# A fused condition and expert kernel on one core: its lead reordered, with eleven unread matmuls in TensorE's waits

## The chip, the cores and the metric

The kernel runs on one core of a Trainium2 chip. The time is the device time of one execution in microseconds, median of three runs. Beside it stands one execution taken by the profiler, whose trace gives the rows below. Engines are named as in the trace: PE is TensorE's matmul, PEld its weight load, DVE is VectorE, ACT is ScalarE, POOL is GpSimd, SP the engine that issues most DMAs. A "q" behind the name is that engine's instruction queue, where DMA issues and register work stand.

## What is computed

```python
selected_W = W[cat_ids];  selected_b = b[cat_ids]          # 64 of 32 matrices, 256 x 256
h = einsum('bti,bio->bto', x, selected_W) + selected_b[:, None, :]   # x: (64, 64, 256) f32
logits = einsum('btd,ed->bte', h, gate_w)                  # 8 experts
top_val, top_idx = top_k(logits, 2);  top_w = softmax(top_val)
y_all = einsum('btd,edm->btem', h, We)                     # We: (8, 256, 256)
out = x + sum over the two experts of y_all[top_idx] * top_w
```

## The kernel before

The 4096 tokens form 32 tiles of 128 tokens, a tile being two batch entries with a 256 x 256 matrix each. Tiles are worked in pairs (G = 2), 16 pairs. In the lead the first two tiles go one by one: a "step" 0 and 1 are tiles 0 and 1, and step n from 2 on is the pair n - 1. So step 2 is the second pair (tiles 2 and 3), step 4 is the fourth.

For each step PE does **turn** (transposes of x, L484), ACT copies them to `x_turn`, PE does **cond** (the product with the selected matrices, L497, 8 matmul records for a tile), ACT copies to `h_tok`, PE does **back** (transposes, L509), DVE adds the bias into `h_f` (`cond_sum`, L349), ACT rounds it to `h_hi` (`h_high`, L271), and POOL forms the rest `h_lo` (L233); for step 0 DVE does that (`first_low`, L357). From the fifth pair on x comes already blocked by DMA (`x_blk`) and DVE turns it.

**experts** (L528) multiplies a tile with the gate and the eight experts in five banks: bank 0 holds the gate's logits and expert 0 (264 columns), banks 1 to 3 two experts each (512 columns), bank 4 one (256 columns). Each bank takes six matmuls, since float32 is made of high and low parts (`we_hi`, `we_lo`; `h_hi`, `h_lo`). In the lead ACT makes `we_hi` of each bank as its weights land (`we_high`, L284), and DVE makes `we_lo` (`we_low`, L423). DVE finds the two best experts (`top_values`, L364, to `weights`, L399; ACT's `exp_second`, L278, between them) and then adds the eight experts in turn (`add_expert`, L416).

The order of work is written out by hand, one list for each engine. An engine takes its instructions in order, so one that waits on a semaphore holds up all behind it. PE's list for tile 0 ends in bank 3, bank 0 of tile 1, bank 4, then cond of step 2, then turn of step 3. Bank 0 of tile 1 waits until DVE has added expert 0 of tile 0, since both use the same PSUM bank.

SP issues the DMAs in one list too: x tiles, the matrices of a pair (four of 256 KB, each behind a register load of its category number, L157 and L158), the expert weights, x blocks and, once a tile's eight adds are done, its output. Matrix buffers are three deep by pairs, so pair 4's matrices (`load_group(3)`) go where pair 1's were. ACT issues three small DMAs, then one matrix of tile 0 (L246) and expert 0's weights (L248).

Of the kernel before, what the change touches and what calls it, by code (L numbers as in the profile page):

```python
# [10 lines left out]
ACT = mybir.ActivationFunctionType  # L11

P = 128
# [8 lines left out]
def build(nc, x, cat, W, bias, gate, We, out):  # L22
# [20 lines left out]
    with ctx:  # L43
        def sb(name, shape, dt=F32):
            return ctx.enter_context(nc.sbuf_tensor(name, shape, dt))
# [4 lines left out]
        def sem(name):  # L50
            return ctx.enter_context(nc.semaphore(name))

        ident = sb("ident", [P, P])
        iota_e = sb("iota_e", [P, E])
        iota_c = sb("iota_c", [C, 1])
# [86 lines left out]
        def whole(g):  # L142

            return g + G
# [94 lines left out]
        @block.scalar  # L239
        def _(act):  # L240
            act.dma_start(cats_all[:], cat.partition_broadcast(C)).then_inc(small_in, 16)
            act.dma_start(bias_sb[:], bias).then_inc(small_in, 16)
            act.dma_start(gate_sb[:], gate).then_inc(small_in, 16)
            act.wait_ge(cats_in, 16)
            c = act.value_load(cats[0:1, 1:2], min_val=0, max_val=C - 1)
            act.dma_start(w_sb[:, 0, 0, 1], W[bass.ds(c, 1)].rearrange("a (k p) o -> p (a k) o", p=P)  # L246
                          ).then_inc(w_in[0][0], 16)
            act.dma_start(we_f[:, :, 0:D], We[0].rearrange("(k p) m -> p k m", p=P)).then_inc(we_in[0], 16)  # L248

            def x_copy(step):  # L250
                g, t = tiles_of(step)
                act.wait_ge(turned, step + 1)
                if step >= G:
                    act.wait_ge(conded, whole(g - 1))
                nc.scalar.activation(x_turn[:, :, t].rearrange("p k g t -> p g k t"), ps_turn[:, t], ACT.Copy).then_inc(xturn_ok, 1)  # L255

            def h_copy(step):
                g, t = tiles_of(step)
                act.wait_ge(conded, step + 1)
                if step >= G:  # L260
                    act.wait_ge(backed, whole(g - 1))
                nc.scalar.activation(h_tok[:, t], ps_cond[:, t], ACT.Copy).then_inc(htok_ok, 1)  # L262

            def h_high(step):
                g, t = tiles_of(step)
                j = g % 2
                act.wait_ge(hf_ok, step + 1)
                if g >= 2:
                    act.wait_ge(banked, (g - 1) * G * (BANKS - 1))
                    act.wait_ge(hlo_ok, whole(g - 2))  # L270
                nc.scalar.activation(h_hi[:, j, t], h_f[:, t], ACT.Copy).then_inc(hhi_ok, 1)  # L271

            def exp_second(u):
                j = u % RING
                act.wait_ge(top_ok, u + 1)
                if u >= RING:
                    act.wait_ge(wt_ok, u - RING + 1)
                nc.scalar.activation(ex[:, j], top[:, j, 0:1], ACT.Exp, bias=top[:, j, 1:2],  # L278
                                     scale=-1.0).then_inc(ex_ok, 1)

            def we_high(n):
                act.wait_ge(we_in[n], 16 * len(EXPERTS[n]))
                cols = slice(EXPERTS[n][0] * D, (EXPERTS[n][-1] + 1) * D)
                nc.scalar.activation(we_hi[:, :, E + cols.start:E + cols.stop], we_f[:, :, cols],  # L284
                                     ACT.Copy).then_inc(wehi_ok, 1)

            x_copy(0)
            act.wait_ge(pre_pe, 1)
            nc.scalar.activation(gate_f[:], ps_exp[1][:, 0:K * E].rearrange("p (k e) -> p k e", k=K),
                                 ACT.Copy).then_inc(pre_copied, 1)  # L290
            act.wait_ge(pre_copied, 1)
            nc.scalar.activation(we_hi[:, :, 0:E], gate_f[:], ACT.Copy).then_inc(gatehi_ok, 1)
            act.wait_ge(pre_pe, 2)
            nc.scalar.activation(bias_t[:].rearrange("p n k b -> p k n b"),
                                 ps_exp[0][:, 0:K * B].rearrange("p (k n b) -> p k n b", k=K, b=BT),
                                 ACT.Copy).then_inc(pre_copied, 1)
            x_copy(1)
            we_high(0)
            we_high(1)
            h_copy(0)  # L300
            h_high(0)
            we_high(2)
            h_copy(1)
            we_high(3)
            h_high(1)
            exp_second(0)
            we_high(4)
            x_copy(whole(1) - 1)
            h_copy(whole(1) - 1)
            x_copy(whole(2) - 1)  # L310
            exp_second(1)
            h_high(whole(1) - 1)
            h_copy(whole(2) - 1)
            x_copy(whole(3) - 1)
            exp_second(2)
            for g in range(1, GROUPS):
                if g + 1 < GROUPS:
                    h_high(whole(g + 1) - 1)
                if g + 2 < GROUPS:
                    h_copy(whole(g + 2) - 1)  # L320
                exp_second(g * G + 1)
                if g + 1 < GROUPS:
                    exp_second(g * G + 2)

        @block.vector
        def _(dve):
# [14 lines left out]
            def cond_sum(step):  # L341
                g, t = tiles_of(step)
                dve.wait_ge(backed, step + 1)
                if step >= G:
                    dve.wait_ge(hlo_ok, whole(g - 1))
                elif step == 0:
                    dve.wait_ge(pre_copied, 2)
                n = t.stop - t.start
                nc.vector.tensor_tensor(h_f[:, t].rearrange("p g k (b t) -> p (g k b) t", b=BT),  # L349
                                        ps_back[:, t].rearrange("p g k (b t) -> p (g k b) t", b=BT),  # L350
                                        bias_t[:, g * G + t.start:g * G + t.stop].rearrange("p g k b -> p (g k b)")
                                        .unsqueeze(2).to_broadcast([P, n * K * BT, T]),
                                        ALU.add).then_inc(hf_ok, 1)
# [66 lines left out]
            def we_low(n):  # L420
                dve.wait_ge(wehi_ok, n + 1)
                cols = slice(EXPERTS[n][0] * D, (EXPERTS[n][-1] + 1) * D)
                nc.vector.tensor_tensor(we_lo[:, :, E + cols.start:E + cols.stop], we_f[:, :, cols],  # L423
                                        we_hi[:, :, E + cols.start:E + cols.stop].bitcast(F32),
                                        ALU.subtract).then_inc(welo_ok[n], 1)

            dve.wait_ge(gatehi_ok, 1)
            nc.vector.tensor_tensor(we_lo[:, :, 0:E], gate_f[:], we_hi[:, :, 0:E].bitcast(F32),
                                    ALU.subtract).then_inc(gatelo_ok, 1)
            we_low(0)  # L430
            we_low(1)
            cond_sum(0)
            first_low()
            we_low(2)
            cond_sum(1)
            we_low(3)
            top_values(0)
            top_experts(0)
            top_as_float(0)
# [2 lines left out]
            hot_sum(0)  # L442
            inverse(0)
            weights(0)
            we_low(4)
            for u in range(TILES):
                add_expert(u, 0)
# [27 lines left out]
        def _(pe):  # L475
# [36 lines left out]
            def experts(u, bank):  # L512
# [16 lines left out]
                                                start=(n == 1), stop=(n == 3 * K))  # L529
                last.then_inc(banked if bank else gated, 1)  # L530

            pe.wait_ge(ident_ok, 1)
            turn(0)
            pe.wait_ge(small_in, 16 * 3)
            for k in range(K):
# [4 lines left out]
            for k in range(K):  # L540
                last = nc.tensor.matmul(ps_exp[0][:, k * B:(k + 1) * B], bias_sb[:, k * P:(k + 1) * P], onehot_c[:],
                                        start=True, stop=True)
            last.then_inc(pre_pe, 1)
            turn(1)
            cond(0)
            back(0)
            pe.wait_ge(pre_copied, 2)
            experts(0, 0)
            cond(1)
            for u in range(TILES):  # L550
                experts(u, 1)
                if u == 0:
                    back(1)
                experts(u, 2)
                if u == 0:
                    turn(whole(1) - 1)
                if u == 1:
                    back(whole(1) - 1)
                    cond(whole(2) - 1)
                    turn(whole(3) - 1)  # L560
                experts(u, 3)
                if u + 1 < TILES:
                    experts(u + 1, 0)
                experts(u, 4)
                if u == 0:
                    cond(whole(1) - 1)
                    turn(whole(2) - 1)

                g = u // G + 1
                if u % G == G - 1:  # L570
                    if g + 1 < GROUPS:
                        back(whole(g + 1) - 1)
                    if g + 2 < GROUPS:
                        cond(whole(g + 2) - 1)
# [18 lines left out]
```

## Time and profile before

| | |
|---|---|
| median of three runs | 242.22 us (240.9, 242.22, 242.29) |
| the profiled execution's own time | 242.39 us |
| its span, first to last instruction | 240.6 us |
| PE busy | 229.0 us, 95% |
| DVE busy | 180.3 us, 75% |
| ACT busy | 35.8 us, 15% |
| POOL busy | 21.6 us, 9% |
| share of the last chain: PE, DVE, DMA | 89%, 4%, 2% |

The chain is followed back from the last instruction, at each step to what released it. PE's busy time is modelled for pipelined matmuls, so the distance from one start to the next tells more of its pace than the duration of one. The profile gives PE's granted clock as full over the whole span.

### The profile page before, as it was taken

Reading aid. Unit: us, or ns where it says so; the run is one execution under the profiler, and the core shown is the slowest. Engines: PE = TensorE matmul, PEld = TensorE weight load, DVE = VectorE, ACT = ScalarE, POOL = GpSimd, SP = SyncE. Lnnn points to the kernel's source line nnn. Section 1 sums busy time; section 2 is a strip of 40 time slices with the busy share of each in tenths; the row PEclk is TensorE's granted clock in tenths of the full one; section 3 lists DMA queues with packets and bytes.
Section 4 is the critical chain, followed back from the end, with each engine's and each line's share of the span. In section 5 each row is a group of like instructions: output and inputs, shape, how many; then the busy total and the mean of one; then the engine's idle time right before and its main releaser. Section 6 shows DMA issues by size and latency. Waiting matters only on the chain.

```text
span 240.6 us, 4317 instructions
## 1 busy us (share of the span) xinstructions
PE 229.0 (95%) x1302; PEld 183.8 (76%) x1302; DVE 180.3 (75%) x614; ACT 35.8 (15%) x80; POOL 21.6 (9%) x24
## 2 busy tenths in 40 slices
PE   3598999999999999999999999999999999999994
PEld 2266767878788787878878787878878787888883
DVE  0428656968968696887868696896869688689885
ACT  3532222020020102020010202002010201001000
POOL 1001022010020202001020201002020200102000
PEclk9999999999999999999999999999999999999999
DMA  4997576727265562827356271736443250000001
GB/s 144 372 327 217 130 203 153 206 54 202 75 168 126 139 166 78 204 65 196 74 153 157 89 204 60 196 76 185 92 125 95 68 154 22 0 22 26 22 23 42
DMA packets 54280, 30.73 MB, mean 128 GB/s; under 512 B 27594, under 2 KB 54258, under 8 KB 54258
## 3 DMA queue, kind: packets, MB, share of 16 engines
q1 hardware_dynamic: 53602, 29.90, 45.3%
q10 hardware_dynamic: 656, 0.57, 0.7%
q8 instruction: 10, 0.16, 0.3%
q14 instruction: 12, 0.10, 0.1%
HBM read 26.26 MB, written 4.19 MB: 127 GB/s over the span
## 4 chain that ended last, share of the span: by engine, by line
PE 89%; DVE 4%; DMA 2%; issue 2%; SPq 1%; ACT 1%; POOL 1%; DVEq 0%
PE ps_exp L528 74%; PE ps_cond L497 12%; PE ps_back L509 3%; DMA we_f<-We_dram 2%; DVE acc L416 2%; POOL h_lo L233 1%; DVE we_lo L423 1%; DVE h_f L349 0%; ACT we_hi L284 0%; SPq L153 0%; SPq L157 0%; ACT h_hi L271 0%; PE ps_turn L484 0%; ACT x_turn L255 0%; SPq L158 0%
## 5 line engine op out<-in xcount | busy, mean ns | idle before, releaser
L416 DVE SCALAR_TENSOR_TENSOR acc<-ps_exp,wt,acc 128x256 f32<-128x256 f32 x224 | 106.8, 477 | 34.9 <-PE ps_exp L528 31.2
L528 PE MATMUL ps_exp<-we_hi,h_hi 128*128 128x512 f32 (+2 forms) x320 | 115.1, 360 | 3.0 <-issue 1.6
L528 PE MATMUL ps_exp<-we_lo,h_hi 128*128 128x512 f32 (+2 forms) x320 | 112.8, 352 | 0.0
L528 PE MATMUL ps_exp<-we_hi,h_lo 128*128 128x512 f32 (+2 forms) x320 | 112.2, 351 | 0.0
L528 PEld LDWEIGHTS ps_exp<-we_hi,h_hi 128*128 128x128 f32 x320 | 60.6, 189 | 18.3 <-issue 9.2
L528 PEld LDWEIGHTS ps_exp<-we_hi,h_lo 128*128 128x128 f32 x320 | 61.0, 191 | 8.7
L528 PEld LDWEIGHTS ps_exp<-we_lo,h_hi 128*128 128x128 f32 x320 | 60.7, 190 | 8.2
L233 POOL TENSOR_TENSOR h_lo<-h_f,h_hi 128x512 fp32r<-128x512 f32 (+1 forms) x16 | 20.6, 1290 | 197.1 <-ACT h_hi L271 197.1
L497 PE MATMUL ps_cond<-w_sb,x_turn 128*64 128x256 f32 x256 | 33.2, 402 | 0.2 <-DMA w_sb<-W_dram 0.2
L278 ACT ACTIVATE ex<-top 128x1 f32<-128x1 f32 x32 | 9.4, 294 | 143.0 <-DVE top L364 143.0
L497 PEld LDWEIGHTS ps_cond<-w_sb,x_turn 128*64 128x64 f32 x256 | 17.5, 141 | 10.5 <-issue 3.9
L271 ACT ACTIVATE h_hi<-h_f 128x512 fp32r<-128x512 f32 (+1 forms) x17 | 10.3, 606 | 39.8 <-DVE h_f L349 39.8
L416 DVE SCALAR_TENSOR_TENSOR acc<-ps_exp,wt,x_sb 128x256 f32<-128x256 f32 x32 | 15.4, 480 | 0.6
L349 DVE TENSOR_TENSOR h_f<-ps_back,bias_t 128x512 f32<-128x512 f32 (+1 forms) x17 | 11.1, 653 | 4.8 <-PE ps_back L509 4.8
L509 PE MATMUL ps_back<-ident,h_tok 128*128 128x128 f32 x64 | 10.1, 278 | 1.4 <-ACT h_tok L262 1.4
L262 ACT ACTIVATE h_tok<-ps_cond 128x512 f32<-128x512 f32 (+1 forms) x17 | 9.5, 557 | 8.2 <-PE ps_cond L497 8.2
L509 PEld LDWEIGHTS ps_back<-ident,h_tok 128*128 128x128 f32 x64 | 7.5, 143 | 2.5 <-ACT h_tok L262 2.2
L364 DVE MAX8 top<-ps_exp 128x8 f32<-128x8 f32 x32 | 5.6, 174 | 4.2 <-PE ps_exp L528 3.3
L338 DVE STREAM_TRANSPOSE x_turn<-x_blk 128x512 f32<-128x512 f32 x12 | 8.4, 701 | 0.0
L399 DVE TENSOR_SCALAR wt<-both,inv 128x8 f32<-128x8 f32 x32 | 7.4, 231 | 1.2
L423 DVE TENSOR_TENSOR we_lo<-we_f,we_hi 128x1024 fp32r<-128x1024 f32 (+1 forms) x5 | 5.0, 1008 | 3.3 <-ACT we_hi L284 3.3
L377 DVE TENSOR_SCALAR first<-iota_e,topf 128x8 f32<-128x8 f32 x32 | 7.4, 231 | 0.0
(31 smaller groups left out, 56.3 us busy)
## 6 DMA issues: line engine op xcount, KB each, us to landing
w_sb<-W_dram SPq DMA_DIRECT2D x63, 256.0 KB, 3.1
x_sb<-x_dram SPq DMA_DIRECT2D x32, 128.0 KB, 2.3
out_dram<-acc SPq DMA_DIRECT2D x32, 128.0 KB, 1.7
x_blk<-x_dram SPq DMA_DIRECT2D x48, 64.0 KB, 2.8
we_f<-We_dram SPq DMA_DIRECT2D x7, 256.0 KB, 4.5
w_sb<-W_dram ACTq DMA_DIRECT2D x1, 256.0 KB, 3.5
we_f<-We_dram ACTq DMA_DIRECT2D x1, 256.0 KB, 4.4
bias_sb<-bias_dram ACTq DMA_DIRECT2D x1, 32.0 KB
```

Source lines behind the costliest of these rows:

```text
L233: nc.gpsimd.tensor_tensor(h_lo[:, j, t], h_f[:, t], h_hi[:, j, t].bitcast(F32), ALU.subtract).then_inc(hlo_ok, 1)
L262: nc.scalar.activation(h_tok[:, t], ps_cond[:, t], ACT.Copy).then_inc(htok_ok, 1)
L271: nc.scalar.activation(h_hi[:, j, t], h_f[:, t], ACT.Copy).then_inc(hhi_ok, 1)
L278: nc.scalar.activation(ex[:, j], top[:, j, 0:1], ACT.Exp, bias=top[:, j, 1:2], scale=-1.0).then_inc(ex_ok, 1)
L338: nc.vector.transpose(x_turn[:].rearrange("p k g t -> p (k g t)"), x_blk[:, j].rearrange("p k c i -> p (k c i)")).then_inc(xturn_ok, 1)
L349: nc.vector.tensor_tensor(h_f[:, t].rearrange("p g k (b t) -> p (g k b) t", b=BT), ps_back[:, t].rearrange("p g k (b t) -> p (g k b) t", b ...
L377: nc.vector.tensor_scalar(first[:, j], iota_e[:], topf[:, j, 0:1], None, ALU.is_equal).then_inc(hot_ok, 1)
L416: nc.vector.scalar_tensor_tensor(out=acc[:, j, e % 2, :], in0=ps_exp[bank][:, at:at + D], scalar=wt[:, j, e:e + 1], in1=before, op0=ALU.mu ...
L423: nc.vector.tensor_tensor(we_lo[:, :, E + cols.start:E + cols.stop], we_f[:, :, cols], we_hi[:, :, E + cols.start:E + cols.stop].bitcast(F32),
L497: last = nc.tensor.matmul(ps_cond[b * T:(b + 1) * T, n, :], x_turn[:, k, n, b * T:(b + 1) * T], w_sb[:, g % WRING, n, b, k], start=(k == 0 ...
L509: last = nc.tensor.transpose(ps_back[:, n, k], h_tok[:, n, k * P:(k + 1) * P], ident[:])
L528: last = nc.tensor.matmul(ps_exp[bank][:, 0:width], h[:, j, t, k, :], w[:, k, cols], start=(n == 1), stop=(n == 3 * K))
```

## The change

PE gets eleven matmuls of the 128 x 128 identity with itself into bank 4's PSUM, which nothing reads: four ahead of turn 0, one ahead of cond 0, one ahead of back 0, and five behind it. cond 0 goes ahead of turn 1. Cond of step 2 goes ahead of bank 0 of tile 1, where it stood behind bank 4 of tile 0. On ACT the DMA of expert 0's weights is issued ahead of the register load for tile 0's matrix, and a one-column copy into a new tile `settled`, which nothing reads, stands ahead of the first copy of x; the copies and roundings of the lead are in another order. On DVE `cond_sum` and `first_low` of step 0 go further ahead, and `cond_sum` of step 1 and the split of bank 3's weights come behind the first tile's top two. SP's list is as before.

```diff
@@ scalar
             act.dma_start(gate_sb[:], gate).then_inc(small_in, 16)
+            act.dma_start(we_f[:, :, 0:D], We[0].rearrange("(k p) m -> p k m", p=P)).then_inc(we_in[0], 16)
             act.wait_ge(cats_in, 16)
...
-            act.dma_start(we_f[:, :, 0:D], We[0].rearrange("(k p) m -> p k m", p=P)).then_inc(we_in[0], 16)
+            act.wait_ge(filled, 3)
+            nc.scalar.activation(settled[:], iota_e[:, 0:1], ACT.Copy)
...
+            h_copy(0)
             x_copy(1)
             we_high(0)
+            h_high(0)
             we_high(1)
-            h_copy(0)
-            h_high(0)
             we_high(2)
             h_copy(1)
             we_high(3)
-            h_high(1)
             exp_second(0)
             we_high(4)
             x_copy(whole(1) - 1)
+            h_high(1)
             h_copy(whole(1) - 1)
@@ vector
+            cond_sum(0)
             we_low(0)
+            first_low()
             we_low(1)
-            cond_sum(0)
-            first_low()
             we_low(2)
-            cond_sum(1)
-            we_low(3)
             top_values(0)
...
             weights(0)
+            we_low(3)
+            cond_sum(1)
             we_low(4)
@@ tensor
+            def keep_busy(times):
+                for _ in range(times):
+                    nc.tensor.matmul(ps_exp[BANKS - 1][:, 0:P], ident[:], ident[:], start=True, stop=True)
+
             pe.wait_ge(ident_ok, 1)
+            keep_busy(4)
             turn(0)
...
             last.then_inc(pre_pe, 1)
+            keep_busy(1)
+            cond(0)
             turn(1)
-            cond(0)
+            keep_busy(1)
             back(0)
+            keep_busy(5)
             pe.wait_ge(pre_copied, 2)
             experts(0, 0)
...
                 experts(u, 3)
+                if u == 0:
+                    cond(whole(1) - 1)
                 if u + 1 < TILES:
                     experts(u + 1, 0)
                 experts(u, 4)
                 if u == 0:
-                    cond(whole(1) - 1)
                     turn(whole(2) - 1)
```

PE's first instructions before, from the start of the program to the first bank; 128x128 is the shape of a matmul's output, x2 two alike in a row:

```order
L484 MATMUL ps_turn<-ident,x_sb 128x128 [waits x_in0,ident_ok]
L484 MATMUL ps_turn<-ident,x_sb 128x128
L536 MATMUL ps_exp<-ident,gate_sb 128x8 [waits small_in]
L536 MATMUL ps_exp<-ident,gate_sb 128x8
L541 MATMUL ps_exp<-onehot_c,bias_sb 128x64 [waits onehot_ok]
L541 MATMUL ps_exp<-onehot_c,bias_sb 128x64
L484 MATMUL ps_turn<-ident,x_sb 128x128 [waits x_in1,xturn_ok]
L484 MATMUL ps_turn<-ident,x_sb 128x128
L497 MATMUL ps_cond<-w_sb,x_turn 64x256 [waits w_in0_0,xturn_ok]
L497 MATMUL ps_cond<-w_sb,x_turn 64x256 x3
L509 MATMUL ps_back<-ident,h_tok 128x128 [waits htok_ok]
L509 MATMUL ps_back<-ident,h_tok 128x128
```

The same stretch now, from behind the transposes of the gate; L539 is the unread matmul, and its four at the very start are not repeated:

```order
L551 MATMUL ps_exp<-onehot_c,bias_sb 128x64 [waits onehot_ok]
L551 MATMUL ps_exp<-onehot_c,bias_sb 128x64
L539 MATMUL ps_exp<-ident 128x128
L501 MATMUL ps_cond<-w_sb,x_turn 64x256 [waits w_in0_0,xturn_ok]
L501 MATMUL ps_cond<-w_sb,x_turn 64x256 x3
L488 MATMUL ps_turn<-ident,x_sb 128x128 [waits x_in1,xturn_ok]
L488 MATMUL ps_turn<-ident,x_sb 128x128
L539 MATMUL ps_exp<-ident 128x128
L513 MATMUL ps_back<-ident,h_tok 128x128 [waits htok_ok]
L513 MATMUL ps_back<-ident,h_tok 128x128
L539 MATMUL ps_exp<-ident 128x128 x5
L532 MATMUL ps_exp<-we_hi,h_hi 128x264 [waits gatelo_ok,welo_ok0,hlo_ok,pre_copied]
```

cond 0 now stands ahead of turn 1, and one and five unread matmuls stand on either side of back 0.

Later on PE, where tile 0's bank 3 ends and tile 1 begins, the order is now:

```order
L532 MATMUL ps_exp<-we_hi,h_lo 128x512
L501 MATMUL ps_cond<-w_sb,x_turn 64x256 [waits w_in1_0,htok_ok,xturn_ok]
L501 MATMUL ps_cond<-w_sb,x_turn 64x256 x3
L501 MATMUL ps_cond<-w_sb,x_turn 64x256 [waits w_in1_1]
L501 MATMUL ps_cond<-w_sb,x_turn 64x256 x3
L532 MATMUL ps_exp<-we_hi,h_hi 128x264 [waits added,hlo_ok]
```

Cond of step 2 (L501, eight matmuls) stood behind the twelve matmuls of banks 0 and 4; it is now ahead of the one that waits on `added`.

## Rows read from the trace of the kernel before

**Rows 1.** The chain that ended last: start us, us, what (lead and first pairs).
```profile
10.08 0.69 PE ps_back L509 x2
...
12.36 1.66 PE ps_exp L528 x6
14.02 1.91 PE ps_cond L497 x8
15.93 2.63 PE ps_exp L528 x6
18.56 0.23 PE ps_back L509 x2
...
22.57 0.49 DVE acc L416
...
23.20 1.68 PE ps_exp L528 x12
24.88 1.88 PE ps_cond L497 x16
26.76 0.60 PE ps_turn L484 x4
...
34.74 1.72 PE ps_exp L528 x12
...
36.90 1.88 PE ps_cond L497 x16
38.78 11.43 PE ps_exp L528 x60
```

**Rows 2.** Timeline of SP's queue, 24 to 36 us.
```profile
24.70 3.51 SPq L153 DMA_DIRECT2D x_sb<-x_dram  x4
29.04 3.81 SPq L158 DMA_DIRECT2D w_sb<-W_dram  x4
...
35.58 0.62 SPq L209 DMA_DIRECT2D out_dram<-acc  x1
```

**Rows 3.** The matrices' own view at 32.4 us: pair 4's last matrix, and its landing.
```profile
L158 SPq DMA_DIRECT2D w_sb<-W_dram x1: 373/373/373, 32.5 to 32.5; - x1
...
DMA to landing us min/median/max: 3.4/3.4/3.4
```

**Rows 4.** Timeline of ACT, 3 to 6 us: start, us, engine, line, operation, shapes.
```profile
3.15 0.43 ACTq L246 DMA_DIRECT2D w_sb<-W_dram  x1
3.62 0.49 ACTq L248 DMA_DIRECT2D we_f<-We_dram  x1
4.14 1.28 ACT L255 ACT_TABLE_LOAD   x1 [4.14 <-issue]
5.43 0.38 ACT L255 ACTIVATE x_turn<-ps_turn 128x256 f32<-128x256 f32 x1
```

**Rows 5.** Timeline of PE at cond 0, and the bias line's matmul records (ns min/median/max).
```profile
6.75 1.97 PE L497 MATMUL ps_cond<-w_sb,x_turn 128*64 128x256 f32 x8 [0.20 <-DMA w_sb<-W_dram]
...
L541 PE MATMUL ps_exp<-onehot_c,bias_sb x4: 416/416/449, 4.3 to 5.0; 32*128 32x64 f32 x4
```

**Rows 6.** DMA issues of 3 to 4 us: KB each, us from issue to landing.
```profile
w_sb<-W_dram ACTq DMA_DIRECT2D x1, 256.0 KB, 3.5
...
we_f<-We_dram ACTq DMA_DIRECT2D x1, 256.0 KB, 4.4
```

**Rows 7.** The expert weights' own view: ACT and DVE work, ns min/median/max, first to last start.
```profile
L284 ACT ACTIVATE we_hi<-we_f x5: 616/1041/1058, 8.0 to 20.7; 128x1024 fp32r<-128x1024 f32 x3, 128x512 fp32r<-128x512 f32 x2
L423 DVE TENSOR_TENSOR we_lo<-we_f,we_hi x5: 684/1215/1226, 8.7 to 22.0; 128x1024 fp32r<-128x1024 f32 x3, 128x512 fp32r<-128x512 f32 x2
```

**Rows 8.** Timeline of DVE, the first tile's top two and weights.
```profile
20.29 0.17 DVE L364 MAX8 top<-ps_exp 128x8 f32<-128x8 f32 x1
...
21.83 0.23 DVE L399 TENSOR_SCALAR wt<-both,inv 128x8 f32<-128x8 f32 x1
```

**Rows 9.** Waits in the first 34 us: engine and line, releaser: us in total, times, longest.
```profile
PE ps_exp L528 <- DVE acc L416: 1.1, 1, 1.1
```

More of the change, by code:

```diff
@@ L51, in sem @@
             return ctx.enter_context(nc.semaphore(name))
+        settled = sb("settled", [P, 1])
         ident = sb("ident", [P, P])
```

## The prediction

> **What bounds the kernel.** I read the chain of waits first [rows 1]. The reader is to see two parts. From 34.74 us on it is PE alone, and it runs without a gap: 1.72 us of banks, back, 1.88 of cond, then 11.43 us of banks, and so on in every pair to the end. The change touches nothing there, so whatever the lead gains or loses at its end is carried to the end of the run one for one. Before 34.74 us the chain changes engine often, and there lie the gains.
>
> The second thing to see is the pace of PE. Six matmuls of a 512-column bank take 2.63 us at 15.93 [rows 1]. Later 60 take 11.43 us: 24 of them are narrow, at 1.68/12 = 0.14 us each, which leaves 8.07/36 = 0.224 us for a 512-column one, or 1.34 us for six. Half the pace early on is the lower of the two clock levels (1.2 and 2.4 GHz), though the profile calls the clock full. It rises by 18.56, since back's two transposes then take 0.23 us, and 0.69 at 10.08 [rows 1]. Until then PE had worked almost without a pause from 12.36: the first bank, cond 1 and bank 1, all at the low level.
>
> Third, the queue of SP, which the chain doesn't show here [rows 2]. From 24.70 to 35.58 it issues one transfer after another and waits for no engine's result (its one wait in the stretch, for cond of step 1, ended at 15.93 [rows 1]). So a faster lead doesn't bring these issues forward. Pair 4's last matrix is issued at 32.5 and lands 3.4 us later [rows 3], at 35.9. PE first needs it in the second half of cond of step 4, at 36.90 + 0.94 = 37.84 [rows 1]. **That leaves 1.9 us of slack, and it caps the gain.**
>
> **The change part by part.**
>
> *ACT's start.* The expert DMA now goes first, its 0.52 us (3.62 to 4.14) ahead of tile 0's matrix instead of behind it [rows 4]. The table load follows the last of the two issues either way and stays at 4.14: it isn't earlier. The one-column copy behind it costs something between nothing and the 0.38 of the far larger copy that follows [rows 4]; I take half, so x's copy moves from 5.43 to about 5.63. It is hidden, as cond 0 waits for a matrix and not for it [rows 5]. The matrix is issued at 3.67 instead of 3.15. It landed 3.5 us after issue [rows 6], at 6.65, and cond 0 began 0.10 later [rows 5]. Bounds for the new landing: 6.65, if the earlier expert transfer clears the queue for it, and 3.67 + 4.4 = 8.07, if it fares as the transfer that stood second on that queue [rows 6]. I take its own latency, the nearest row: 7.17, and cond 0 at 7.27, 0.52 late. The Trainium skill (DMA: Bandwidth & Descriptors, "Queues, rings and completion order") says that each DMA engine consumes one issuer's descriptors in ring order and takes turns between issuers; this speaks against the new order, since the matrix stands behind 256 KB on ACT's rings. By that rule the landing is nearer 8.07, and the sum below would be 0.9 us worse at cond 0; the trace agrees so far [rows 6], as the second transfer took 0.9 us longer than the first.
>
> *Fillers.* The bias matmuls are the nearest row: four records start over 4.3 to 5.0, 0.233 us apart, each lasting 0.416 [rows 5]. An unread matmul is one full float32 matmul like them, two records, 0.47 us at the low clock if records overlap and 0.83 if they don't. I take 0.47, as the bias records did overlap. The first four cost 1.9 us and run while PE has nothing before x lands; at worst they delay turn 0 by some 0.1, hidden by the table load. The fifth runs while the matrix is awaited.
>
> *From cond 0 to the first bank.* cond 0 takes 1.97 [rows 5], to 9.24. turn 1 (0.47) and a filler (0.47) follow, so back 0 starts at 10.18; before it was 10.08 [rows 1], where it waited behind ACT's two roundings. From back's start to the first bank took 2.28 us (12.36 - 10.08), through DVE, ACT and DVE. Less back's own 0.69 that is three operations of about 0.5 each: DVE's sum, ACT's rounding (done at about 11.9 now), DVE's rest. DVE now also splits bank 0 beside the rounding, 0.68 [rows 7], of which all but 0.2 is covered: 12.66. But PE itself is held until back (0.47) and five fillers (2.35) are out: 13.0. So the first bank starts **0.6 late**. This is the price of the fillers, and it buys the clock.
>
> *The clock.* PE is now busy from 7.27 on without a pause. Steady work now begins 5.1 us sooner (7.27 against 12.36), and I move the rise by as much, from 18.56 to 13.5; the bounds are a clock already up at the first bank and one that rises at 18.56 as before. I count the first bank at the low clock, 1.66, and all behind at the high one: first bank to 14.66, cond 1 0.94 to 15.6, bank 1 1.34 to 16.94, back 0.23, bank 2 to 18.5, turn of step 2 0.44 (four transposes, twice back's 0.23 but for rounding) to 18.94. Before, cond 1 and bank 1 took 1.91 + 2.63 = 4.54 where they now take 2.28.
>
> *What is late next: DVE.* ACT rounds banks 1 and 2 by about 14.0 (two of 1.04 [rows 7], from about 11.9), DVE splits them by 15.4 (two of 1.22): in time for PE. Then the top two. Before they took 22.06 - 20.29 = 1.77 us [rows 8]. Now ACT's exponential stands behind the copy of step 1 (from 15.6) and the rounding of bank 3 (1.04), so it ends at 17.35 and the weights at about 18.1. Bank 3's split (1.22) follows: 19.35. Bank 3 on PE is held by 0.4 us, 19.35 to 20.7.
>
> *Cond of step 2 ahead of the add.* It runs 20.7 to 22.6 (1.88 [rows 1]). Before, PE waited 1.1 us for the first add [rows 9], which is 0.49 long and starts at 22.57 [rows 1]. Now the add ends at about 21.0 (19.35, plus a sum of 0.5, the split of 0.68 and 0.49), under the cover of cond: no wait. Twelve narrow matmuls follow (1.68), and turn of step 3 starts at 24.3 instead of 26.76: **2.46 earlier**. From there the chain took 7.98 us to 34.74 (ACT's copy and exponential, DVE's adds, cond_sum, ACT's rounding, POOL) and is unchanged, so tile 2's first bank comes at 32.28. PE's own work in that stretch (two turns and a back at 0.44 each, three wide banks at 1.34, cond 1.88) would be done by 31.5, so the chain and not PE sets it.
>
> *The cap.* Cond of step 4 would start at 36.90 - 2.46 = 34.44, and its second half at 35.38. The matrix lands at 35.87, and PE starts 0.10 later: 35.97. Against 37.84 that is **1.87 us** gained. Of the 2.46, 0.6 goes into a wait for the matrix that wasn't there.
>
> *Sum.* 242.39 (the profiled execution's own time; span 240.6) - 1.87 = 240.5 us. The profiled one lies 0.17 above the median of 242.22, which I leave, since the cap holds by a transfer and not by the clock's rise. A measurement here can't tell less than about 1% from no change, 2.4 us: below 239.8 is faster, above 244.6 slower.
>
> **The rivals.**
>
> *A, the matrix is no cap.* SP's four x issues took 3.51 us [rows 2] where an issue otherwise takes about 0.43 (the nearest, cond's matrix on ACT, 0.43 [rows 4]); if that stall is shorter, the matrix lands up to 1.8 us sooner. Then the lead's own gain counts: 2.46 gives 239.9. With the matrix at 6.65 and the clock up at 11 to 12, tile 2's first bank could come at 30.6, a gain of 4.1: 238.3. For it: the early expert transfer uses an idle queue. Against it: nothing in SP's list changed. Chance 0.14.
>
> *B, the lead gives less than the cap.* The landing at 8.07, or a clock that rises two or three us later, takes 0.6 to 2 us from the 2.46: 240.6 to 242.3. Chance 0.18.
>
> *C, slower: the fillers are dear and don't count for the clock.* Place: the five behind back 0. Price: 0.83 each, with the one ahead of back 5.0 in all, so the first bank starts at about 15.2. If the clock rises only behind the same real work as before, that stays at the low level (1.66 + 1.91 + 2.63 = 6.2) to 21.4; then 0.23 + 1.34 + 0.44 + 1.34 + 1.88 + 1.68 bring turn of step 3 to 28.3, 1.55 later than before: 243.9. It decides from the point where tile 0's bank 3 ends after 23.2. Against it: the bias records overlapped. Chance 0.06.
>
> *D, the clock falls in the new wait.* PE idles 0.5 to 2 us for the matrix at about 34 to 36. If the clock fell and PE had to do as much at the low level again as at the start, 6.2 us of work, half of that is lost, 3.1: 243.6. Against it: after the wait of 1.1 us [rows 9] twelve narrow matmuls took 1.68, the full pace [rows 1]. The Trainium skill (TensorE: Matmul & The Clock Gate, "HAM oscillation") describes this loss for matmuls that wait on a DMA in every round. The trace shows no fall after a wait of that size. Chance 0.03.
>
> The change says it loads the table early, and by the order above it doesn't; the sum has that already.
>
> **How the numbers follow.** The cap case has 0.59 and gives 240.5, give or take 0.5 for the landing. The range from 238.9 to 242.4 takes it in with B and about half of A: 0.59 + 0.18 + 0.07 = 0.84. Faster by over 1%: A but for its slow end, 0.12, and 0.07 from an early landing in the main case: 0.19. Slower by over 1%: the bad halves of C and D, 0.05. The rest, 0.76, is within 1%.
>
> **What would show it.** Cond 0 should start near 7.3 and the first bank near 13, with narrow matmuls 0.14 apart or better from cond 1 on. PE should not wait for the add ahead of tile 1's first bank. Tile 2's first bank should start at 31 to 32.5. Then, in the middle of cond of step 4, PE should wait for a matrix until about 36, and the first 512-column bank behind it start near 36.9 (before 38.78). The table load should still start at 4.14. The prediction is wrong if SP's issue of pair 4's matrices moves, if a wait appears in every pair behind the lead, or if the six of bank 1 still take 2.6 us.

## The result, and the profile after

| | before | after |
|---|---|---|
| median of 20 runs | 242.12 us | 240.61 us |
| lowest, highest | 240.90, 243.23 | 239.81, 241.59 |
| profiled execution, its span | 242.39, 240.6 | 240.10, 238.3 |
| PE busy | 229.0 us, 95% | 230.2 us, 97% |

The ratio is 0.9939, 95% interval 0.9922 to 0.9956: 1.5 us or 0.6% faster, which is within the 1% that the prediction called no change. The two profiled executions lie 2.3 us apart, since the one before is above its median and the one after below.

The chain of waits after, lead and first pairs (start us, us, what), answers to [rows 1]:

```profile
3.59 5.16 DMA w_sb<-W_dram
...
8.88 1.97 PE ps_cond L501 x8
10.86 0.62 PE ps_turn L488 x2
11.48 0.43 PE ps_exp L539 x2
11.90 0.44 PE ps_back L513 x2
...
13.83 0.97 PE ps_exp L532 x6
14.80 1.01 PE ps_cond L501 x8
15.82 1.60 PE ps_exp L532 x6
...
21.07 1.88 PE ps_cond L501 x16
22.95 1.64 PE ps_exp L532 x12
24.60 0.45 PE ps_turn L488 x4
...
32.43 1.71 PE ps_exp L532 x12
34.14 0.44 PE ps_back L513 x4
34.58 1.88 PE ps_cond L501 x16
36.46 3.66 PE ps_exp L532 x15
```

The reader is to see three things. Tile 0's matrix took 5.2 us to land, so cond 0 starts 2.1 us later than before. From the first bank on PE is at the high clock level: cond 1 takes 1.01 us instead of 1.91, bank 1 1.60 instead of 2.63. And cond of step 4 runs through in 1.88 us, with no wait in its middle. Its end is at 36.46 where it was 38.78: that is the 2.3 us.

Set against [rows 1], the start times show where the 2.3 us come from. cond 0 is 2.1 us late (8.88 against 6.75) and the first bank still 1.5 us late (13.83 against 12.36). The back behind bank 1 is 1.1 us early (17.42 against 18.56): between the two, PE at the high level gave 2.6 us. Turn of step 3 is 2.2 us early (24.60 against 26.76): the wait for the add, which is gone, gave the other 1.0.

SP's queue after, which answers to [rows 2], and pair 4's last matrix, which answers to [rows 3]:

```profile
25.03 2.04 SPq L154 DMA_DIRECT2D x_sb<-x_dram  x4
27.90 3.81 SPq L159 DMA_DIRECT2D w_sb<-W_dram  x4
```

```profile
L159 SPq DMA_DIRECT2D w_sb<-W_dram x1: 372/372/372, 31.3 to 31.3; - x1
...
DMA to landing us min/median/max: 3.7/3.7/3.7
```

The four x issues took 2.04 us instead of 3.51, so the last matrix went out at 31.3 instead of 32.5 and landed at 35.0, half a us ahead of its use at 34.58 + 0.94 = 35.52. All of PE's waits after:

```profile
PE ps_cond L501 <- DMA w_sb<-W_dram: 2.7, 1, 2.7
PE ps_exp L539 <- POOL ident L224: 1.7, 1, 1.7
PE ps_exp L532 <- POOL h_lo L234: 0.3, 1, 0.3
PE ps_exp L532 <- DVE h_lo L361: 0.3, 1, 0.3
```

The wait for the add [rows 9] is gone; one of 2.7 us for tile 0's matrix has come.

ACT's table load, which answers to [rows 4], is where it was, as forecast:

```profile
3.59 0.42 ACTq L248 DMA_DIRECT2D w_sb<-W_dram  x1
4.05 1.28 ACT L252 ACT_TABLE_LOAD   x1 [4.05 <-issue]
5.34 0.20 ACT L252 ACTIVATE settled<-iota_e 128x1 f32<-128x1 f32 x1
5.45 0.36 ACT L259 ACTIVATE x_turn<-ps_turn 128x256 f32<-128x256 f32 x1
```

### The profile page after: what moved, and what is told of

Read it like the earlier page. It is cut to its first block, busy times and chain, and to the rows that moved or that the text cites. A ratio compares the mean times of both kernels' runs of the same rounds, so it can differ in the third digit from the quotient of the medians.

```text
span 238.3 us, 4361 instructions
## 1 busy us (share of the span) xinstructions
PE 230.2 (97%) x1324; PEld 186.4 (78%) x1324; DVE 179.9 (75%) x614; ACT 35.7 (15%) x81; POOL 21.1 (9%) x24
## 4 chain that ended last, share of the span: by engine, by line
PE 91%; DVE 3%; DMA 2%; ACTq 1%; issue 1%; ACT 1%; POOL 1%; DVEq 0%
PE ps_exp L532 75%; PE ps_cond L501 12%; PE ps_back L513 3%; DMA w_sb<-W_dram 2%; DVE acc L420 1%; PE ps_turn L488 1%; POOL h_lo L234 1%; DVE h_f L353 0%; ACTq L247 0%; ACT h_hi L275 0%; DVE we_lo L427 0%; ACT x_turn L259 0%; ACTq L244 0%; ACTq L243 0%; PE ps_exp L539 0%
## 5 line engine op out<-in xcount | busy, mean ns | idle before, releaser
L501 PE MATMUL ps_cond<-w_sb,x_turn 128*64 128x256 f32 x256 | 32.3, 394 | 2.7 <-DMA w_sb<-W_dram 2.7
L501 PEld LDWEIGHTS ps_cond<-w_sb,x_turn 128*64 128x64 f32 x256 | 17.2, 139 | 12.8 <-issue 6.0
L275 ACT ACTIVATE h_hi<-h_f 128x512 fp32r<-128x512 f32 (+1 forms) x17 | 10.3, 606 | 36.8 <-DVE h_f L353 36.8
L382 DVE TENSOR_SCALAR second<-iota_e,topf 128x8 f32<-128x8 f32 x32 | 7.2, 225 | 0.0
```

Of the source, the lines that this page charges most:

```text
L501: last = nc.tensor.matmul(ps_cond[b * T:(b + 1) * T, n, :], x_turn[:, k, n, b * T:(b + 1) * T], w_sb[:, g % WRING, n, b, k], start=(k == 0 ...
```

## The experiments

The changed kernel's time came out near the sum, but the cap (PE's wait for pair 4's last matrix) wasn't there in its profile, and tile 0's matrix was much later than I had taken it. Theory H: the matrix behind the expert transfer costs the lead some two us. Theory C: the unread matmuls raise the clock and win about as much. Cap theory: pair 4's matrices hold the end as soon as the lead gets faster. The rivals are in the expectations. Each run is compared with the kernel before on its own chip.

| run | median us | ratio to before | 95% interval |
|---|---|---|---|
| e1_matrix_first | 239.83 | 0.9917 | 0.9887 to 0.9947 |
| e2_no_unread | 242.09 | 0.9987 | 0.9961 to 1.0014 |
| e3_cond_behind | 241.27 | 0.9960 | 0.9940 to 0.9980 |
| e4_unread_only | 240.94 | 0.9948 | 0.9924 to 0.9972 |
| e5_expert_dma_only | 243.62 | 1.0061 | 1.0039 to 1.0083 |
| e6_cond_only | 240.54 | 0.9940 | 0.9917 to 0.9964 |
| e7_pair4_sooner | 237.96 | 0.9833 | 0.9809 to 0.9856 |
| e8_before_pair4 | 241.90 | 0.9998 | 0.9980 to 1.0016 |
| e9_change_pair4 | 241.09 | 0.9956 | 0.9937 to 0.9976 |
| e10_pair4_no_unread | 238.61 | 0.9877 | 0.9833 to 0.9922 |
| e11_table_early | 238.12 | 0.9847 | 0.9815 to 0.9878 |
| e12_three_unread | 238.00 | 0.9832 | 0.9801 to 0.9863 |

### The order of two transfers on ACT (e5, e1)

e5 is the kernel before with this alone, e1 the changed kernel with it undone:

```diff
+            act.dma_start(we_f[:, :, 0:D], We[0]...).then_inc(we_in[0], 16)
             act.wait_ge(cats_in, 16)
             c = act.value_load(cats[0:1, 1:2], min_val=0, max_val=C - 1)
             act.dma_start(w_sb[:, 0, 0, 1], W[bass.ds(c, 1)]...).then_inc(w_in[0][0], 16)
-            act.dma_start(we_f[:, :, 0:D], We[0]...).then_inc(we_in[0], 16)
```

> The kernel before with only the transfer of expert 0's weights issued ahead of tile 0's matrix on ACT. Theory H: the matrix lands at 8.7 to 9.7 instead of 6.65, cond 0 starts 2 to 3 us late. What of it reaches the end: cond 0 to bank 0 had ACT's two roundings (8.0 to 9.74) as cover before, so 1 to 2.5 us: 243.2 to 244.8. Rival (the transfers share the engines either way): 242.1.

> The changed kernel with the expert 0 transfer back behind tile 0's matrix on ACT. In the changed kernel that matrix landed 5.2 us after issue and cond 0 started at 8.88 us (6.75 before). Theory H (that order costs the lead two us): cond 0 back at about 6.8, the first bank 1.5 to 2 us sooner than 13.83, tile 2's first bank at 30.4 to 31 (32.43 now). Then two theories part. Lead alone sets the end: 2 us off, 238.6 us. Cap by pair 4's matrices (last one lands 34.6 to 35.9): PE waits for them in cond of step 4, and only 0 to 1 us comes off, 239.6 to 240.6. Rival to H (the two transfers share the engines either way): cond 0 still near 8.9, 240.6.

e5 is 1.5 us slower than the kernel before: theory H. Its chain (start, us, what) has cond 0 2.65 us late; the first bank is late by 1.65, since the back behind it had ACT's roundings as cover:

```profile
9.40 1.99 PE ps_cond L497 x8
11.85 0.69 PE ps_back L509 x2
14.01 1.66 PE ps_exp L528 x6
```

That is the price of the order as it was changed. It has two parts that no run separates: the matrix is issued 0.44 us later (3.59 against 3.15), and it takes 5.7 us to land instead of 3.5. In all fourteen profiles the second of ACT's two 256 KB transfers took longer than the first, whichever it was: with the matrix first 3.3 to 3.6 us and then 4.3 to 5.6 for the expert weights, with the expert weights first 3.0 to 3.5 and then 5.2 to 6.0 for the matrix.

In e1 the matrix landed in 3.5 us again and cond 0 started at 6.83. Its timeline of PE then shows what the lead is limited by next:

```profile
6.83 1.97 PE L501 MATMUL ps_cond<-w_sb,x_turn 128*64 128x256 f32 x8 [0.65 <-DMA w_sb<-W_dram]
...
30.91 0.39 PE L532 MATMUL ps_exp<-we_hi,h_hi 128*128 128x264 f32 x1 [0.29 <-POOL h_lo L234]
34.82 1.08 PE L501 MATMUL ps_cond<-w_sb,x_turn 128*64 128x256 f32 x8 [0.75 <-DMA w_sb<-W_dram]
```

Tile 2's first bank came 1.5 us sooner than in the changed kernel (30.91 against 32.43), but the second half of cond of step 4 stood 0.75 us for pair 4's last matrix. The end came 0.9 us sooner in the profile. By the ratios it is 0.5 us (0.2%), with overlapping intervals. The median hides two groups: nine of e1's twelve runs lie at 239.19 to 240.39 us, three at 241.95 to 242.15.

### Pair 4's matrices (e7, e8, e9)

The same edit on e1, on the kernel before and on the changed kernel:

```diff
             load_group(2)
+            sp.wait_ge(conded, whole(0))
+            load_group(WRING)
             load_x_blocks(BLOCKED)
...
-                if u % G == 0 and u // G + WRING < GROUPS:
+                if u % G == 0 and u and u // G + WRING < GROUPS:
```

> The kernel of e1_matrix_first with pair 4's four matrices issued ahead of the first x blocks and x tiles 8 to 11 on SP, so about 5 us sooner. Cap theory: e1's two waits in cond of step 4 (0.6 and 0.8 us) go, the lead sets the end, tile 2's first bank stays at 30.9, and 1.0 to 1.4 us come off e1: 238.5 to 238.9. Rival (the wait only moves, to the x blocks or to pair 5's matrices): the same as e1, 239.8, with a new wait in the trace.

> The kernel before with the same move of pair 4's matrices. There the last one landed 1.9 us ahead of its use, so cap theory says no change: 242.2, give or take 0.4. Rival (earlier matrix traffic helps or hurts the transfers around it): more than 0.5 us either way.

> The changed kernel, all of it, with pair 4's matrices issued ahead of the first x blocks and x tiles 8 to 11. In the changed kernel's profile PE didn't wait for them (first bank of tile 2 at 32.43, cond of step 4 from 34.58), but its runs spread from 239.8 to 241.6. If pair 4's matrices hold it up in most other runs: 0.3 to 0.8 us off the median, 239.8 to 240.3, and a narrower spread. If the lead alone sets the median: 240.6 and the same spread.

On e1's lead the edit takes 2.0 us off by the ratios (0.9917 and 0.9833), more than expected, and 1.3 us between the two profiled executions (239.19 and 237.89). The expectation read e1's waits wrongly: of its two waits for a matrix, the one of 0.65 us is ahead of cond 0 and only the one of 0.75 us stands in cond of step 4. That one is gone, and tile 2's first bank came 0.34 us sooner too (30.57 against 30.91). The five runs lie within 0.2 us (237.84 to 238.04), and e1's upper group is gone. That those three runs waited still longer for pair 4's matrices would fit, but none of them was profiled. The chain of e7 runs through cond of step 4:

```profile
12.30 0.73 PE ps_exp L534 x6
...
22.73 0.45 PE ps_turn L490 x4
...
30.57 1.72 PE ps_exp L534 x12
32.28 0.44 PE ps_back L515 x4
32.72 1.88 PE ps_cond L503 x16
```

On the kernel before it changes nothing, as its matrices had slack. On the changed kernel no gain shows either (0.9956 against 0.9939, intervals overlapping). So the cap exists, but it doesn't set the changed kernel's median. In its profile the lead left the matrix half a us of slack; whether single other executions wait for it isn't shown. The spread of the changed kernel's runs (1.8 us) stayed too (1.6 us in e9). In the five profiles of kernels with the expert transfer first, cond 0 started at 8.88 (the changed kernel), 9.73, 9.76, 9.40 and 9.13 (e2, e3, e5, e9); with the matrix first it started between 6.59 and 6.91 in all nine (before, e1, e4, e6, e7, e8, e10, e11, e12). The matrix's landing is thus one source of the spread. e7 against e9 is the price of the transfers' order with no cap behind it: 0.9833 against 0.9956, 3.0 us. In their profiles it is 2.1 us at tile 2's first bank (30.57 and 32.67) and 2.5 us at the end; the profiled execution of e9 is the shortest of its twelve.

### The unread matmuls (e4, e2, e10, e12)

e4 adds them alone to the kernel before, e2 takes them from the changed one, e10 from e7; e12 is e7 with three instead of five behind back 0:

```diff
             back(0)
-            keep_busy(5)
+            keep_busy(3)
```

> The kernel before with the eleven unread matmuls alone (four ahead of turn 0, one ahead of cond 0, one ahead of back 0, five behind it). Theory C: the clock is up by cond 1, cond 1 and bank 1 take 1.0 and 1.6 instead of 1.9 and 2.6, the first bank is at most 0.6 late, and 1 to 2 us come off: 240.2 to 241.2. Rival (they only hold PE up, as DVE sets the lead): 242.2 to 242.8.

> The changed kernel without its eleven unread matmuls. Theory C (they raise the clock early): bank 1 of tile 0 takes 2.6 us again instead of 1.6, cond 1 1.9 instead of 1.0; the first bank starts no later than 13.8, but turn of step 3 comes 1.5 to 2.5 us later than 24.6: 242 to 243 us. Rival (the order alone does it): within 0.4 us of 240.6.

> The kernel of e7_pair4_sooner (237.96 us) without its eleven unread matmuls, so with pair 4's cap out of the way. Theory C (they raise the clock): bank 1 takes 2.4 to 2.6 us instead of 1.6 and cond 1 1.9 instead of 1.0; PE loses 1.8 to 2.6 us there, gets 0.6 back at the first bank: 239.3 to 240.2, with more spread. Rival (the clock comes up about as early without them): 237.4 to 238.2.

> The kernel of e7_pair4_sooner with three unread matmuls behind back 0 instead of five. In its trace the five end where the first bank starts, 12.30, some 0.6 us after its operands are there. If they hold PE up and the clock still rises in time: first bank at 11.8 and 0.2 to 0.5 us off, 237.5 to 237.8. If the clock needs them: 238.2 or more, with bank 1 slower than 1.6 us.

Alone they bring 0.5% (e4), and without them the changed kernel is at the time of the one before (e2): theory C. The chain of e2 has bank 0 and cond 1 at the low level. Bank 1 is there only in its first matmul, so it takes 1.79 us and not the 2.6 that was expected:

```profile
14.43 1.66 PE ps_exp L532 x6
16.09 1.91 PE ps_cond L501 x8
18.00 1.79 PE ps_exp L532 x6
```

From cond 0 to turn of step 3 e2 took 17.02 us (9.73 to 26.75), the changed kernel 15.72: 1.3 us for the unread matmuls. The rest of the distance between these two profiles is tile 0's matrix, 0.85 us later in e2's.

All fourteen profiles bear on theory C. In the eight with unread matmuls (after, e1, e3, e4, e7, e9, e11, e12) cond 1 ran at the high level, 1.0 us. In five of the six without (before, e2, e5, e6, e8) it took 1.9 us, the low one; e10 is the exception.

e4 also ran into the cap. Tile 2's first bank came at 32.28, 2.46 us sooner than before, and SP's stall was there, this time in the x blocks; the piece of cond stands behind the matrix in its chain:

```profile
21.92 3.61 SPq L175 DMA_DIRECT2D x_blk<-x_dram  x4
```

```profile
31.87 4.16 DMA w_sb<-W_dram
36.08 1.08 PE ps_cond L497 x8
```

e10 was the surprise. Its six runs are 237.73, 237.74, 237.76, 239.47, 240.12 and 240.20: three at e7's time or a little below, three 1.5 to 2.2 us above its median. The one half is what the rival expected, the other what theory C did. The profiled one is the shortest (237.73). Its timeline of PE has the first bank's narrow matmuls 0.12 us apart, the high level, without a filler, and behind a wait of 1.56 us:

```profile
11.29 0.36 PE L534 MATMUL ps_exp<-we_hi,h_hi 128*128 128x264 f32 x1 [1.56 <-DVE h_lo L363]
11.49 0.28 PE L534 MATMUL ps_exp<-we_lo,h_hi 128*128 128x264 f32 x1
11.61 0.28 PE L534 MATMUL ps_exp<-we_hi,h_lo 128*128 128x264 f32 x1
```

e2 has the same list on PE and its first bank, behind a wait of the same 1.56 us, at the low level. So the same order of work on PE doesn't fix the moment of the rise. The fillers hardly shorten the best case: the lowest of the 17 runs of e7, e11 and e12, which have them, is 237.34 us, the lowest of e10's six 237.73. But none of the 17 is above 238.92, and three of e10's six are. So the fillers take away the long runs. That these are the runs with a late rise is argued from the size (bank 0 and cond 1 took 3.57 us in e2's profile and 1.74 in e7's); none of e10's long runs was profiled. e12 is as e7 (the first bank at 11.72 instead of 12.30, tile 2's first bank at 30.31 instead of 30.57, and the medians equal), so two of the five can go.

### The place of cond of step 2 (e6, e3)

e6 does it alone on the kernel before, e3 undoes it in the changed one:

```diff
                 experts(u, 3)
+                if u == 0:
+                    cond(whole(1) - 1)
                 if u + 1 < TILES:
                     experts(u + 1, 0)
                 experts(u, 4)
                 if u == 0:
-                    cond(whole(1) - 1)
                     turn(whole(2) - 1)
```

> The kernel before with only cond of step 2 ahead of bank 0 of tile 1. There PE waited 1.1 us for the first add. Theory: cond runs in that wait, turn of step 3 comes 1.1 us sooner, and 1.0 us comes off, 241.2, since pair 4's matrices leave 1.9 us. Rival (the wait moves on, into DVE's next adds): 242.1.

> The changed kernel with cond of step 2 back behind bank 4 of tile 0. In the changed kernel the first add ended at 20.7 us and bank 3 of tile 0 at about 21.1, so bank 0 of tile 1 would find it done. Theory N (the place of cond is worth nothing once the add is early): 240.6, give or take 0.3, no wait for the add. Rival, as the prediction had it (cond covers a wait): 0.3 to 1.1 us slower, with a wait for the add in the trace.

e6 alone is worth 0.6% (0.9940), as much as the whole change: where PE waited 1.1 us for the add, cond now stands, and its chain reads

```profile
21.79 1.88 PE ps_cond L497 x16
23.66 1.65 PE ps_exp L528 x12
25.31 0.45 PE ps_turn L484 x4
```

against turn of step 3 at 26.76 before. Of these 1.45 us the wait makes up 1.1. Some 0.3 came ahead of it, from a first bank 0.09 us sooner and a bank 1 of 2.42 us instead of 2.63, which isn't the edit's doing. In the changed kernel the place is worth less. e3 waits for the add for 0.2 us only:

```profile
PE ps_exp L532 <- DVE acc L420: 0.2, 1, 0.2
```

From cond 0's start to turn of step 3 e3 took 15.95 us (9.76 to 25.71) and the changed kernel 15.72. The ratios differ by 0.2%, with overlapping intervals; the profiles account for 0.23 us by the order and for 0.9 us by a matrix that landed later in e3's profiled execution, which isn't the edit's doing.

### The table load (e11)

On e7, the copy and with it the load go ahead of the register load:

```diff
+            act.wait_ge(filled, 3)
+            nc.scalar.activation(settled[:], iota_e[:, 0:1], ACT.Copy)
             act.wait_ge(cats_in, 16)
```

> The kernel of e7_pair4_sooner with the one-column copy, and so ACT's table load, ahead of the register load and the matrix's transfer. The load would start near 2.3 us instead of 4.1 and x's copy at about 4.1 instead of 5.5. Since cond 0 waits for its matrix until 6.9, theory: no change, 238.0 give or take 0.2. Rival (the queue behind the copy goes later, and the matrix with it): 0.3 to 1 us slower.

```profile
2.25 1.28 ACT L248 ACT_TABLE_LOAD   x1 [2.25 <-issue]
3.21 0.42 ACTq L251 DMA_DIRECT2D w_sb<-W_dram  x1
```

Here the load is really early, the matrix is issued 0.06 us later than in the kernel before, and nothing comes of it: 238.12 against 237.96, intervals overlapping.

## Why the prediction came out right, and where it didn't

The time (240.5 forecast, 240.61 measured), the verdict and the lead's gain (2.46 forecast, 2.3 in the profile) were right, but the cause that was named for the end was not, and two terms of the lead were off by 1.6 us each and cancelled. That the median came within 0.1 us of the forecast is therefore luck. The sum also started from one execution's 242.39 and took 1.87 off it, where the profiled executions lie 2.3 us apart and the medians 1.5.

- **The cap** is the step that failed. I took SP's stall in the x issues as fixed, 3.51 us, since its list waits for no engine. It was 2.04 in the changed kernel's profile, and in e1 to e6, which have the same list, it lay between 2.04 and 3.40. So pair 4's last matrix was issued at 31.3 and not at 32.5, which is one of the prediction's own signs of being wrong, and PE didn't wait for it. I had read one execution's stall as a property of the list. The mechanism is real: in e4 tile 2's first bank came at 32.28, SP stalled in the x blocks (3.61 us), and PE waited 0.64 us for the matrix until 36.08; the sum had 32.28, 0.6 and 35.97. But in the changed kernel's profile it didn't bind, and e9 shows nothing of it in the median. What happened was the lead's gain, case A of the rivals in its mechanism, less what the matrix took.
- **Tile 0's matrix** was mis-sized. I took its old latency of 3.5 us from the new issue, landing at 7.17, with 8.07 as the upper bound. It took 5.2, and 6.0 in e2 and e3, so the bound was broken as well: it landed at 8.8 to 9.6. The Trainium skill's rule (DMA: Bandwidth & Descriptors, "Queues, rings and completion order"), which the prediction set beside the sum, pointed the right way: the landing was beyond the later of the two bounds, though no run tells how much of it is the place behind the expert transfer and how much the later issue. Cond 0 was 1.6 us later than forecast.
- **The clock and the fillers** were better than forecast. Fillers were taken at 0.47 us each and the first bank at the low level, 1.66. From back's start to the first bank's end I had 4.5 us (10.18 to 14.66), and it took 2.9 (11.90 to 14.80): the level rose among the five fillers behind back. That gave the 1.6 us back, 0.7 in the first bank and 0.9 ahead of it. From cond 1 on every start was within some 0.5 us of the forecast one. Bank 1 took 1.60 instead of 1.34, so turn of step 2 came at 19.02 (18.5); the other starts were nearer: bank 1 15.82 (15.6), cond of step 2 21.07 (20.7), turn of step 3 24.60 (24.3), tile 2's first bank 32.43 (32.28).
- **The fillers' price**: two records together in 0.43 us (11.48 to 11.90) at the low level, against 0.47. The row behind the 0.47 was less near than the prediction says, since the bias records write 64 columns and the fillers 128. The sum had the fillers hold PE until 13.0, 0.6 us late. In the changed kernel's profile they held nothing: PE still waited 0.3 us for DVE's `h_lo` behind them. In e7, where the ten records behind back 0 took 1.95 us, they held the first bank by 0.6 us, which e12 gave back without any gain in the median.
- **The wait for the add** is gone, as forecast, and the 7.98 us from turn of step 3 to tile 2's first bank took 7.83.
- **The table load** was nothing, as forecast, and e11 shows that even a really early one is nothing.
- Of the rivals, C (the fillers dear and of no use to the clock) is refuted by e4 and e2. D had nothing to fall in here; in e1, where PE did wait 0.75 us in cond of step 4, the eight records behind it took 1.08 us, the pace of the high level. B's price was added up wrongly: 0.6 to 2 us less than a gain of 2.46 is 240.5 to 241.9, not 240.6 to 242.3.

The parts don't add up: alone, cond's place gives 0.6%, the unread matmuls 0.5%, the transfers' order -0.6%; together with the rest of the reordering they give 0.6%. That rest (cond 0 ahead of turn 1, ACT's and DVE's lists) was not run by itself. The nearest pair of profiles is e6 and e10, which differ by it up to the first bank: the first bank starts at 12.27 and at 11.29. So it is worth about 1 us there, and in the changed kernel it covers a part of the matrix's delay. The order of the transfers costs 3.0 us where nothing else binds (e7 against e9), and the best kernel of the study, e7, keeps all of the change but that, with pair 4's matrices sooner: 237.96 us, 1.7% faster than the kernel before (ratio 0.9833, 0.9809 to 0.9856) and 1.1% faster than the changed one.

Open: why SP's four x issues take 2.04 us in most profiles and up to 3.51 in others. From the first x block's issue to the end of pair 4's, SP needed 9.5 to 10.3 us in the four profiles with unread matmuls and SP's list of before (after, e1, e3, e4) and 10.3 to 10.9 in the four without (before, e2, e5, e6). That may be chance in eight profiles, and no run tells. How much of the 20 runs' spread before comes from the clock's rise and how much from transfers isn't split either; e8's profile, with the order of before, had bank 1 in 1.71 us where the profile before had 2.63.

## What to carry to other kernels

When a transfer that starts the chain shares a queue with one that nobody needs yet, issue it first; the other's "idle queue" is what the first needs a microsecond later. A slack read in one profile is a sample: before it is used as a cap, ask which issue in front of it stalled, and whether that stall is there each time. Unread matmuls in the waits of a short lead brought the high clock level earlier in every profile that has them, and three behind back 0 did as well as five here.

## What the runs showed of the hardware

- The same transfer of 256 KB landed 3.3 to 3.6 us after issue as the first large one on its queue (nine profiles), and 5.2 to 6.0 us after, behind another of 256 KB issued 1.3 us ahead of it (five profiles), with the same list on SP. The one ahead of it took 3.0 to 3.5.
- TensorE's level rose at different moments in executions of the same order: bank 1 took 2.63 and 1.71 us in two profiles with PE's list as before, though the profile gives the granted clock as full throughout. Behind a wait of 1.56 us the first bank was at the high level in e10 and at the low one in e2, which have the same list on PE.
- With unread matmuls in the lead's waits cond 1 took 1.0 us in eight of eight profiles; without, it took 1.9 us in five of six.
- Four DMA issues in a row on SP, with the same list, took 2.04 us in some executions and up to 3.51 in others.
